# Wo and ten of the 32 weight groups of h1 read from a 2-byte copy in memory, in a differential-attention and ternary feed-forward block

## What was changed

During the gate stage twelve more DMAs, each 1 MB as bfloat16, go from memory to memory on GpSimd's queue: the two halves of Wo after the gate load k = 2, and two groups of h1 after each of the gate loads k = 3 to 7. Loads of Wo then read the copy in all four chunks, and loads of h1's groups 0 to 9 read it in chunks 1 to 3 (30 of the 128 loads of h1). Chunk 0 reads h1 from float32 as before. GpSimd waits for the copies before the first load that reads them. Everything else, the plan of TensorE too, is the same.

```diff
+NH1B = 10
...
+    wo_b = D("wo_b", [2, 128, 4096], BF16, kind="Internal").ap()
+    h1_b = D("h1_b", [NH1B, 128, 4096], BF16, kind="Internal").ap()
...
     def fetch_src(key):
         if key[0] == "g":
-            kind, _, a = groups[key[1]]
+            kind, c, a = groups[key[1]]
+            if kind == H1 and c and a < NH1B:
+                return h1_b[a]
             return (h1_d if kind == H1 else h2_d)[a]
         if key[0] == "s":
             return w3_b[4 * key[2] + key[3]]
-        return wo_d[key[2]]
+        return wo_b[key[2]]
...
             pool.dma_start(wbuf[slot], w12_d[k]).then_inc(s_w[slot], 16)
-            if k >= 8:
+            if k == 2:
+                for dh in range(2):
+                    pool.dma_start(wo_b[dh], wo_d[dh]).then_inc(s_wob, 16)
+            elif 3 <= k < 8:
+                for a in range(2 * k - 6, 2 * k - 4):
+                    pool.dma_start(h1_b[a], h1_d[a]).then_inc(s_h1b, 16)
+            elif k >= 8:
                 pool.dma_start(w3_b[k - 8], w3_d[k - 8]).then_inc(s_w3b, 16)
         for k, (key, _) in enumerate(plan.fetch):
             fetch_wait(pool, 20 + k)
             if key[0] == "s":
                 pool.wait_ge(s_w3b, 128)
+            elif key[0] == "w":
+                pool.wait_ge(s_wob, 32)
+            elif groups[key[1]][0] == H1 and groups[key[1]][1] == 1:
+                pool.wait_ge(s_h1b, 16 * NH1B)
```

More of the change, by code:

```diff
@@ L553, in build @@
     s_w3b = sem("s_w3b")
+    s_wob = sem("s_wob")
+    s_h1b = sem("s_h1b")
     s_w = sems("s_w", 5)
```

## The computation

```python
xn = layernorm(x)                                  # x: 4 x 4096 x 1024, float32
# attention: 16 heads, each with two score maps of width 32 and values of width 64
aw = softmax(q @ k.T)                              # q, k, v from xn @ Wq.T, Wk.T, Wv.T
aw = aw[:, :, 0] - lam * aw[:, :, 1]
attn = rmsnorm(aw @ v) * g * (1 - LAMBDA_INIT)
attn = attn @ Wo.T                                 # 1024 x 1024
# feed-forward, ternary weights with a scale for each output
h = silu((xn @ w1.T) * s1) * ((xn @ w2.T) * s2)    # 1024 -> 4096
h = gelu((h @ h1.T) * sh1)                         # 4096 -> 4096
h = gelu((h @ h2.T) * sh2)                         # 4096 -> 4096
h = (h @ w3.T) * s3                                # 4096 -> 1024
out = x + attn + h
```

## The kernel as it stood

| | before |
|---|---|
| median of the runs | 3879.59 us |
| span of the profiled execution (core 3) | 3878.9 us |
| spans of cores 0 to 7 | 3859.0, 3876.5, 3863.3, 3878.9, 3878.3, 3862.0, 3875.9, 3862.7 us |
| PE (TensorE) busy | 3776.8 us, 97% |
| DVE busy | 2797.7 us, 72% |
| ACT busy | 2705.8 us, 70% |
| GpSimd's DMA queue (weights) | 341.99 MB, 48.2% of the 16 DMA engines |
| the other DMA queue | 172.53 MB, 15.2% |
| read from memory by the core | 772.41 MB |

### One profiled run, no edit

One profiled execution on the slowest core, in us unless ns is written; L12 is line 12 of the kernel. 1 busy time (PEld: TensorE's weight loads), 2 busy tenths in 40 slices (PEclk: granted clock), 3 DMA queues, 4 the chain that ended last, 5 costly groups with the idle time before them and its releaser, 6 DMA issues.

```text
span 3878.9 us, 62175 instructions; the slowest of 8 cores (3859.0 to 3878.9 us)
## 1 busy us (share of the span) xinstructions
PE 3776.8 (97%) x21634; PEld 1512.0 (39%) x21634; DVE 2797.7 (72%) x1912; ACT 2705.8 (70%) x2687; POOL 176.7 (5%) x347
## 2 busy tenths in 40 slices
PE   5999999999999999999999998999999989999999
PEld 2444444433333333333333333333333333333333
DVE  4443111158888888888888897888888978888882
ACT  1332111158888888788888886888888868888881
POOL 0000000000000000000000000000000000000000
PEclk8999999999999999999999999999999989999999
DMA  8345455366666656886666568776765568666655
GB/s 183 101 107 110 104 103 107 70 124 127 130 129 126 126 132 180 167 163 130 126 128 129 127 182 173 132 130 131 132 127 132 173 146 158 126 129 129 127 124 166
DMA packets 162300, 518.49 MB, mean 134 GB/s; under 512 B 15408, under 2 KB 64560, under 8 KB 121040
## 3 DMA queue, kind: packets, MB, share of 16 engines
q0 software_dynamic: 46272, 341.99, 48.2%
q1 hardware_dynamic: 115728, 172.53, 15.2%
HBM read 772.41 MB, written 58.72 MB: 214 GB/s over the span
## 4 chain that ended last, share of the span: by engine, by line
PE 91%; DMA 4%; DVE 2%; issue 1%; ACT 1%; SPq 0%; DVEq 0%; ACTq 0%; POOLq 0%
PE psF L1042 47%; PE psV L1127 11%; PE pM L1198 11%; PE psM L1110 8%; PE ppj L1162 6%; PE psF L1052 4%; DMA xt<-x 2%; DVE acc L1476 1%; DMA wb<-h1m 1%; PE psF L1069 1%; PE psF L1081 1%; DMA vb<-v_scr 1%; ACT e L1304 1%; DVE accb L1480 0%; DMA wb<-w_b 0%
## 5 line engine op out<-in xcount | busy, mean ns | idle before, releaser
L1476 DVE TENSOR_TENSOR acc<-acc,e 128x2048 f32<-128x2048 f32 x832 | 1904.5, 2289 | 127.3 <-ACT e L1309 72.4
L1304 ACT ACTIVATE e<-psM,biasb 128x1536 bf16<-128x1536 f32 x1024 | 1576.1, 1539 | 428.0 <-PE psL L1110 221.2
L1042 PE MATMUL psF<-xn_own,wb 128*128 128x512 bf16 x4096 | 974.5, 381 | 12.1 <-DMA wb<-h1m 12.1
L1042 PE MATMUL psF<-bufX,wb 128*128 128x512 bf16 x4096 | 969.9, 381 | 8.5 <-DMA wb<-h1m 8.5
L1042 PEld LDWEIGHTS psF<-xn_own,wb 128*128 128x128 bf16 x4096 | 362.4, 98 | 501.8 <-issue 133.6
L1042 PEld LDWEIGHTS psF<-bufX,wb 128*128 128x128 bf16 x4096 | 363.6, 98 | 497.4 <-issue 125.4
L1127 PE MATMUL psV<-e,vb 128*64 128x512 bf16 x4096 | 492.5, 383 | 3.9 <-DMA vb<-v_scr 3.9
L1198 PE MATMUL pM<-xn_own,wb 128*128 128x512 bf16 x2048 | 442.3, 379 | 1.6 <-DVE stg L1393 1.1
L1110 PE MATMUL psM<-qb,kb 32*128 32x512 bf16 x3072 | 401.4, 385 | 11.9 <-ACT e L1304 8.6
L1309 ACT ACTIVATE e<-psR,biasb 128x512 bf16<-128x512 f32 x512 | 347.9, 679 | 0.1
L1309 ACT ACTIVATE e<-psL,biasb 128x512 bf16<-128x512 f32 x512 | 347.7, 679 | 0.1
(11 more groups left out here) (107 smaller groups left out, 2109.1 us busy)
## 6 DMA issues: line engine op xcount, KB each, us to landing
wb<-h1m POOLq DMA_DIRECT2D x128, 1024.0 KB, 9.5
wb<-h2m POOLq DMA_DIRECT2D x128, 1024.0 KB, 8.8
kb<-k_scr SPq DMA_DIRECT2D x128, 256.0 KB, 5.0
vb<-v_scr SPq DMA_DIRECT2D x128, 256.0 KB, 5.5
wb<-w_b POOLq DMA_DIRECT2D x32, 1024.0 KB, 6.5
xt<-x SPq DMA_DIRECT2D x32, 512.0 KB, 8.6
wb<-w12m POOLq DMA_DIRECT2D x16, 1024.0 KB, 11.6
a_scr<-astg SPq DMA_DIRECT2D x32, 384.0 KB, 9.3
```

What stands on the lines that cost most here:

```text
L1042: t = pe.matmul(pf, wbuf[slot][:, 128 * n:128 * (n + 1)], src_of(kind, c)[:, 512 * n:512 * (n + 1)], start=(n == 0), stop=(n == 31))
L1304: act.activation(eb[i % NE][:, 0:1536], psM, AF.Exp, bias=biasb[:, h:h + 1]).then_inc(s_exp, 1)
L1476: dve.tensor_add(acc, acc, ee).then_inc(s_add, 1)
```

## Forecast, written ahead of the run

TensorE was taken to set the time, with its waits left to win: 20.5 + 3.9 + 8 = 32 us, less a sixth 27, against about 1 us lost to copies. From 3879.6 us this gave 3853 us (3839 to 3872, 8 in 10).

## Measured

Slower: a run takes 1.6% more time than it did.

The changed kernel took 3945.45 us (median of 4 runs, 3942.03 to 3947.6) beside 3879.6 us for the kernel before: the ratio is 1.016, with a 95% interval of 1.0146 to 1.0173, so it became 1.6% slower. The profiled execution was core 7's, with a span of 3943.3 us; the other cores lay between 3928.3 and 3941.9 us.

The account below looks back on a forecast made before the run.

Parts of the forecast that it names:

- what bounds the kernel and what the reads win: Chunks 2 and 3 starts: TensorE sets the time; halved reads remove its waits and lost clock, 32 us, counted as 27.
- 8 us for the clock that falls around them: Starts of chunks 2 and 3: full-speed time lost to the lower granted clock beyond the waits, 8 of 11 us.
- took off a sixth: Starts of chunks 2 and 3: other traffic and the late-requested first h1 group cut the gain from 32 to 27 us.
- the gate weights can be late: Gate stage: weights are asked for about four pairs ahead, so two copies between them (34 us) can be absorbed.
- what the copies cost in the gate stage: Gate stage: the twelve added copies would lose about 1 us there.
- the price of a copy: Gate stage: each of twelve copies takes 17.0 us from issue to landing, two 34 us even if nothing overlapped.
- The stated way to the other side: Gate stage: copies pile up, TensorE waits for gate weights, only half the gain comes: 3913 us; slower by over 0.2% had 0.05.
- The chance of 0.05 for slower: Whole kernel: chance 0.05 of slower by over 0.2%, beside 0.86 for faster and 0.09 for within 0.2%.

## Review

### Why the kernel became slower, and where the prediction failed

**The main cause.** Twelve memory-to-memory copies were put on GpSimd's DMA queue in the gate stage, six of them within about 4 us right where it begins and four more within the next 54 us. The DMA engines served that queue and SyncE's queue in turn (656 packets of each from 425 to 495 us), and with copies in it a packet of GpSimd's queue took 1.70 us on average in place of 0.71, so SyncE's small packets crawled: the store of the last block of V to memory took 137.6 us in place of 31.1, the first store of gated values was issued at 504.75 us in place of about 397, VectorE ran out of its three staging buffers, and TensorE stood still once for 88.1 us. Bunched copies are the cause, and neither their volume nor one wait in a program: with the same twelve copies spread, one or two behind each of the gate loads 5 to 15, the kernel was 0.38% faster than before and the stall 16.8 us at most; with the copies held until the V store had landed, the stall was still 90.5 us and the kernel 1.38% slower; with the same copies cut into shorter packets it was 44.3 us and 0.37%.

**Right: what bounds the kernel and what the reads win.** The prediction said that TensorE's waits for h1's weights and V at the starts of chunks 2 and 3, 24.4 us, with 8 us for the clock that falls around them, could be won, and took off a sixth: 27 us. From the first h1 matmul to the end the changed kernel takes 27.4 us less, slowest core against slowest. That the two agree to 0.4 us is luck: waits for h1, V and Wo fell by 24.0 us, other waits grew by 3.1 us (2.9 of them for w3), and what is left, about 6.5 us, is presumably the clock, for which 8 us had been counted; so the terms differ and cancel. On single cores this part became shorter by anything from 18.0 to 31.9 us. With the copies made but the reads undone the waits came back (20.4 us for h1, 4.2 for V, 3.4 for Wo) and the kernel went to 2.31% slower. How this relief splits between fewer bytes of h1 and of Wo was not tried apart.

**Right: the gate weights can be late.** It said that each load of gate weights is asked for about four pairs of output groups ahead and that two copies between loads can be absorbed. The loads landed in 42.3 us in place of 11.5, and TensorE waited for none of them.

**Wrong: what the copies cost in the gate stage, "I expect about 1 us lost there".** This is the step that failed. The stage became 90.8 us longer. The sum looked only at transfers of the queue into which the copies were put, and took the other queue for untouched. The row that would have warned was in the trace of before, the stores of V (us from issue to landing, smallest, median, largest):

```profile
DMA to landing us min/median/max: 5.1/6.0/31.1
```

The largest is the last V store, at just this place, with four gate loads queued against it. SyncE was thus already held for 30.6 us there, and what it holds is a ring of three buffers, about 41 us of work for TensorE (three groups of 13.8 us). Scaled from four transfers to ten (four gate loads and the six copies queued with them), 31.1 us becomes 78 us, an estimate that breaks that margin; it measured 137.6 us.

**Wrong: the price of a copy.** The prediction priced a copy at 17.0 us from issue to landing, the time of a single w3 copy behind a gate load, and took 34 us for two as something a pair of gate groups of 28 us could absorb. It took landing times for room. Queued in a bunch, the copies of h1 took 73.1 us to land. With the copies queued the DMA engines had a share of 0.93 to 1.15 from 400 to 500 us, while the prediction read 0.40 there before and did not ask who else needed the rest.

**The stated way to the other side** was a pile-up of copies and gate loads in which TensorE waits for gate weights, at 3913 us. The side was right and so was the pile-up, but not the victim: it was a store of another queue, three steps away from TensorE, and the time came out higher, 3945.45 us. The chance of 0.05 for slower was too small, since what the trace of before showed of the V store was not in it.

### What to carry to other kernels

- Background copies on an otherwise idle-looking queue are paid by every queue that shares the DMA engines. With turns of one packet each, the smaller the pieces of a queue, the fewer bytes it moved: 0.34 MB in 656 turns with the V store, 1.13 MB in 672 with the larger pieces of the loads and gate stores. Before adding them, look up what the other queues have in flight in that stretch, how long their landings already are, and how deep the ring behind them is.
- Put such copies one at a time, behind work that is paced by the computing engines, so that their queue runs empty in between: ten copies in three bunches within 58 us cost a stall of 88.1 us, twelve spread over eleven gate loads at most 16.8 us.
- A wait of TensorE for VectorE (`astg`) was a DMA wait three steps back, and the chain called its head "another core or an unknown queue". The landing times of the stretch, next to those of the kernel before, named it at once.

### What the runs showed of the hardware

- Two DMA queues with work were served packet for packet, though their packets differ widely in size: 656 to 656 packets with 8.82 and 0.34 MB, 437 to 435 with 3.19 and 0.22 MB, 672 to 672 with 10.49 and 1.13 MB. With the copies cut into pieces of 4 KB it became 1511 to 242 (2.06 and 0.12 MB).
- Copies from memory to memory in long packets raised the mean packet time of their queue from 0.71 us (loads alone) to 1.70 us (loads and copies).
- While TensorE stood still the granted clock was 0.50, the lower of its two levels, 1.2 GHz, and 0.60 over the window in which work came back, where the first ten matmuls took 0.44 us each in place of 0.22. The Trainium skill ("TensorE: Matmul & The Clock Gate", Part 1: The HAM clock gate) gives 1.2 GHz as the level of an idle TensorE, and this trace agrees.
